# Routing of a two-layer attention and expert kernel done per pair of batches during the attention, its rows scattered to regions of their experts

## The chip, the cores and the metric

The kernel runs on one core of a Trainium2 chip. Times are device microseconds (us) of one execution. The engines are TensorE (PE), VectorE (DVE), ScalarE (ACT), GpSimd (POOL) and SyncE (SP), which only issues DMAs here.

## What is computed

There are two layers over 32 batches of 256 tokens with 128 channels, so 8,192 tokens. Each layer runs attention with 16 heads of 8 channels and then sends each token to two of eight experts. Cut to what matters, the reference is:

```python
h = _layernorm(x, axis=-1) * (1 + ca) + sa
x = x + ga * attention(h)                 # per batch, causal
h = _layernorm(x, axis=-1) * (1 + cb) + sb
# layer 0: router logits, top 2, softmax; pos = rank of the token in its expert,
# counted over all tokens before it (cumsum), keep = pos < C; gelu MLP 128-512-128
# layer 1: logits + gate_b, top 2, softmax; MLP of four matrices per expert
x = x + gb * experts(h)
```

The rank of a token in its expert (layer 0) depends on every token ahead of it.

## The kernel before

Every engine runs its own written-out program, and semaphores join them. For each layer `l` there are four stages.

Attention: `steps` (L266 to L282) goes over steps k from -4 to 35. In step k each engine does pieces for several batches: `stage(n, work)` does `work` for batch k+n. Nine steps ahead of the middle and nine behind it are written out; the middle 22 batches are a hardware loop of two steps each (L278). In layer 0 the VectorE step is roots, `front_slots`, `back_logits`, `back_values`, the two norms, `front_copies`, `back_residual`, `mean_squares`. A GpSimd step in layer 0 is the causal masks (L483), `values`, `front`, `residual` and `back` (L497/L498 scale and shift the normed row `hB` that the router and the experts read). In layer 1 it has in addition `gather_y` (L500 to L513, four indirect DMAs that fetch the layer 0 expert rows of a batch, after two copies of their indices) and `combine_y` (L524 to L528, which adds them to `X`). SyncE stores `hB` to `h_dram`, 128 KB per batch. On TensorE the names are L862/L865 scores, L955/L957 values, L968 `transposed_o`, L992 `transposed_h2`, L998 router; in layer 1 L911/L915 are the scores and L922 to L931 other score products from which VectorE takes maxima (L1281/L1285).

Routing: when the logits of all batches stand in `LG`, VectorE finds both experts of every token, TensorE forms prefix counts with two kinds of matmul, VectorE works out the slot of every token in a list sorted by expert, and then that list is inverted: `factors` on VectorE and `scaled` on ScalarE write one-hot matrices, and `invert` on TensorE multiplies them (16 groups of 8). The result `gat_i` says which token stands in each slot. All of this stands between the last logits and the first expert tile.

Experts: 71 tiles of 256 slots. SyncE loads the weights of the tile's expert (`weights`, L363 to L365) three tiles ahead; GpSimd gathers the 256 rows by two indirect DMAs (L577 in layer 0, L596 in layer 1); TensorE transposes them (L1081), and forms the products L1093 to L1117. In layer 1 GpSimd also scatters the results to the tokens (L605).

At last `final` adds the layer 1 results to `X` and stores it. The order of all work is what is written in the `step` functions.

## Time and profile before

| what | us |
|---|---|
| three runs | 2285.72, 2291.53, 2292.35 (median 2291.53) |
| profiled execution | 2279.61 |
| its span | 2277.8 |

Busy shares of the span are PE 76%, DVE 57%, POOL 54%, ACT 47%. They are averages over stages that differ much; a window inside a stage is to be read instead. A row of a timeline gives the start in the span, the duration, the engine, the line and the operation, and in brackets the idle time of the engine ahead of it and what ended it. Where neighbours are alike, one row stands for them, with the duration of all from first start to last end.

### The profile page before, as it was taken

The numbers are of one execution on the slowest core, as the hardware profiler recorded it, in microseconds if no ns is written. First come the engines' busy times: TensorE is split into PE (matmuls) and PEld (weight loads), VectorE is DVE, ScalarE is ACT, GpSimd is POOL, SyncE is SP. The second block draws the span as 40 slices with busy tenths as digits, with TensorE's granted clock in tenths as the row PEclk, the third lists the DMA queues.
The fourth block names the chain that finished last, engine by engine and source line by source line (L and its number), as shares of the span: only waits on it lengthen the run. The fifth ranks groups of instructions, "written<-read, shape, count | busy, mean of one in ns | idle before, by whom it ended". The sixth has DMA issues, their size and how long they took to land.

```text
span 2277.8 us, 51534 instructions
## 1 busy us (share of the span) xinstructions
PE 1740.1 (76%) x16508; PEld 1239.0 (54%) x16508; DVE 1300.8 (57%) x3722; ACT 1061.7 (47%) x1771; POOL 1231.6 (54%) x1630
## 2 busy tenths in 40 slices
PE   4787787873479999658888888888884559999970
PEld 1455454542258888535555555555552248788860
DVE  6888888877922221145666666666656923333326
ACT  2988889883622222114444444444441623333327
POOL 3555555552045444256676776767631047777760
PEclk6999999996579999959999999999996579999995
DMA  2111111110046666410111111111100046566647
GB/s 59 30 43 40 32 41 41 32 28 17 0 136 180 189 184 187 118 29 25 41 35 38 35 34 37 32 37 32 34 19 11 0 155 193 186 197 192 200 130 222
DMA packets 129848, 186.39 MB, mean 82 GB/s; under 512 B 18379, under 2 KB 102607, under 8 KB 129760
## 3 DMA queue, kind: packets, MB, share of 16 engines
q1 hardware_dynamic: 103328, 145.65, 20.5%
q0 software_dynamic: 17728, 35.43, 6.8%
q10 hardware_dynamic: 8704, 4.20, 0.6%
q8 instruction: 47, 0.77, 0.1%
q14 instruction: 41, 0.34, 0.1%
HBM read 154.73 MB, written 31.39 MB: 82 GB/s over the span
## 4 chain that ended last, share of the span: by engine, by line
PE 40%; DVE 24%; issue 12%; DMA 10%; POOL 7%; ACT 5%; DVEq 1%; ACTq 1%; POOLq 0%; SPq 0%
DMA probs_all<-exp 9%; PE ps L1093 8%; PE ps L1117 5%; PE ps L911 4%; PE ps L1103 4%; DVE QKx L1281 3%; PE ps L931 2%; PE ps L955 2%; POOL yin L513 2%; PE ps L926 2%; PE ps L837 2%; PE ps L915 2%; PE ps L862 1%; PE ps L875 1%; DVE QT L1425 1%
## 5 line engine op out<-in xcount | busy, mean ns | idle before, releaser
L483 POOL TENSOR_SCALAR_AFFINE_SELECT probs_all<-probs_all 128x512 f32<-128x512 f32 (+1 forms) x384 | 303.0, 793 | 316.3 <-ACT probs_all L675 187.2
L1093 PE MATMUL ps<-xT,probs_all 128*128 128x256 f32 x1136 | 284.0, 394 | 47.3 <-DMA probs_all<-exp 28.9
L675 ACT ACTIVATE probs_all<-ps 128x1024 f32<-128x1024 f32 x192 | 196.7, 1024 | 243.3 <-PE ps L911 135.4
L1093 PEld LDWEIGHTS ps<-xT,probs_all 128*128 128x128 f32 x1136 | 207.9, 193 | 89.1 <-issue 44.9
L1457 DVE COPY xT<-ps 128x256 f32<-128x256 f32 x142 | 60.3, 425 | 311.9 <-PE ps L1081 311.9
L1281 DVE TENSOR_REDUCE QKx<-ps 128x4 f32<-128x1024 f32 x128 | 156.9, 1226 | 115.7 <-PE ps L931 112.5
L1117 PE MATMUL ps<-probs_all,tanh 128*128 128x128 f32 x1704 | 214.2, 276 | 1.8 <-DVE yo L1473 1.2
L1117 PEld LDWEIGHTS ps<-probs_all,tanh 128*128 128x128 f32 x1704 | 207.9, 192 | 6.1 <-issue 1.5
L596 POOL DMA_INDIRECT QKx<-h_dram,gat_i x142 | 138.3, 974 | 133.8 <-DVE gat_i L1450 90.8
L672 ACT ACTIVATE probs_all<-tanh 128x1024 f32<-128x1024 f32 x192 | 198.0, 1069 | 0.0
L663 ACT ACTIVATE tanh<-ps 128x1024 f32<-128x1024 f32 x192 | 186.8, 1034 | 20.0 <-PE ps L862 20.0
L765 ACT ACTIVATE tanh<-ps 128x1024 f32<-128x1024 f32 x71 | 72.7, 1024 | 242.1 <-PE ps L1117 220.3
L911 PE MATMUL ps<-QT,KT_all 32*128 32x256 f32 x1024 | 147.8, 405 | 48.0 <-ACT QT L657 24.8
L577 POOL DMA_INDIRECT xg<-h_dram,idx x142 | 136.1, 958 | 80.9 <-POOL idx L573 57.5
L605 POOL DMA_INDIRECT y_dram<-yo,sca_i x142 | 143.3, 1010 | 62.4 <-issue 38.6
L955 PE MATMUL ps<-probs_all,Vx 128*32 128x256 f32 x2048 | 158.2, 404 | 15.2 <-POOL probs_all L483 14.9
L922 PE MATMUL ps<-KT_all,QTa 32*128 32x256 f32 x1024 | 150.3, 412 | 12.4 <-DVE QKx L1281 9.6
L513 POOL DMA_INDIRECT yin<-y_dram,yidx x128 | 123.4, 964 | 57.7 <-issue 29.8
L1285 DVE TENSOR_REDUCE QKx<-ps 128x8 f32<-128x1024 f32 x64 | 78.5, 1226 | 119.7 <-PE ps L931 119.7
L773 ACT ACTIVATE tanh<-ps,probs_all 128x256 f32<-128x256 f32 x142 | 59.6, 471 | 183.2 <-PE ps L1093 183.2
L1103 PE MATMUL ps<-oT,probs_all 128*128 128x256 f32 x568 | 136.2, 383 | 0.1
L911 PEld LDWEIGHTS ps<-QT,KT_all 32*128 32x128 f32 x1024 | 93.4, 187 | 77.7 <-issue 33.2
(215 smaller groups left out, 3713.2 us busy)
## 6 DMA issues: line engine op xcount, KB each, us to landing
probs_all<-exp SPq DMA_DIRECT2D x71, 707.0 KB, 4.3
probs_all<-exp SPq DMA_DIRECT2D x71, 512.0 KB, 4.3
modB<-mod_dram SPq DMA_DIRECT2D x64, 192.0 KB, 3.0
y_dram<-yo SPq DMA_DIRECT2D x71, 128.0 KB, 4.0
modF<-mod_dram SPq DMA_DIRECT2D x64, 128.0 KB, 3.3
h_dram<-hB SPq DMA_DIRECT2D x64, 128.0 KB, 2.9
probs_all<-y_dram SPq DMA_DIRECT2D x32, 256.0 KB, 3.8
X<-x SPq DMA_DIRECT2D x32, 128.0 KB, 2.4
```

Source lines behind the costliest of these rows:

```text
L483: nc.gpsimd.affine_select(out=v, in_=v, compare_op=ALU.is_ge, fill=0.0, base=0, pattern=[[0, v.shape[1]], [1, P]], channel_multiplier=-1). ...
L513: nc.gpsimd.indirect_dma_start(out=yin[b.parity][:, k, t, :], out_offset=None, in_=y_dram[0][:, :], in_offset=bass.IndirectOffsetOnAxis(yi ...
L663: nc.scalar.activation(tanh[f][:, :], ps[:, 2 * f:2 * f + 2, :].rearrange("p a b -> p (a b)"), ACT.Tanh, scale=QK_SCALE / SOFTCAP).then_in ...
L672: nc.scalar.activation(dst, tanh[f][:, :], ACT.Exp, scale=SOFTCAP).then_inc(q["exp_done"][f], 1)
L675: nc.scalar.activation(dst, ps[:, 0:2, :].rearrange("p a b -> p (a b)"), ACT.Exp, scale=QK_SCALE).then_inc(q["exp_done"][f], 1)
L911: last = nc.tensor.matmul(ps[:, i, v * S:(v + 1) * S], KTf[b.parity][rows, 2 * kind + v, 0:P], QTm[b.parity][rows, kind * S:(kind + 1) * S ...
L922: nc.tensor.matmul(ps[:, 2 + i, v * S:(v + 1) * S], QTx[rows, kind_x * S + P:(kind_x + 1) * S], KTf[x.parity][rows, 2 * kind_x + v, :], st ...
L955: last = nc.tensor.matmul(o, v[:, 0, :], probs[f][:, first:first + S], start=f == 0 and kind == 0, stop=False)
L1093: last = nc.tensor.matmul(o[:, f * ST:(f + 1) * ST], we[j.slot(4)][:, f * P:(f + 1) * P], xT[j.phase % 2][:, :], start=True, stop=True)
L1103: last = nc.tensor.matmul(ps[:, 6, g * ST:(g + 1) * ST], we[j.slot(4)][:, at:at + P], hz[j.phase % 2][:, f * ST:(f + 1) * ST], start=f == ...
L1117: last = nc.tensor.matmul(ps[:, bank, s_ * P:(s_ + 1) * P], hid[j.phase % 2][:, h0 + f * ST + s_ * P:h0 + f * ST + (s_ + 1) * P], we[j.slo ...
L1281: ins = V.reduce_max(QKs[:, b.parity, 1, 0, 8 * kind + 4 * half:8 * kind + 4 * half + 4, HD], ps[:, 2:4, :].rearrange("p r (v n) -> p (r v ...
```

## The change

Routing is spread over the attention. In every odd step of a pair VectorE compares the eight logits of each token of a pair of batches with each other (`compare`, `count`: how many experts beat this one), writes one-hot rows of the first and second expert (`choose`), TensorE adds up the counts over the tokens ahead (`prefix`, six small matmuls in bf16), and VectorE reads out rank, row and logit of both choices (`pick`, `place_rows`). The row address is the start of the expert's region in a new DRAM table `x_dram` (8 regions of 8,448 rows) plus the rank; GpSimd scatters each batch's `hB` rows there with four indirect DMAs (`scatter_h`), seven batches behind. `hB` has eight buffers instead of two, and the store to `h_dram` is gone. TensorE's bank 7 now holds the prefix result too, and `transposed_o`, `transposed_h2` and the router wait until VectorE has read it (`ranks_read`).

After the attention a chain of some 13 small operations finds the expert and the first row of each tile. The ends of the regions are filled with empty rows by eight DMAs of 256 rows. The experts' rows come by one plain DMA per tile on SyncE's queue (`rows_in`), each ahead of the weights of the same tile. GpSimd has no gather in the expert stages. In layer 1 a row carries two more numbers, its target and its expert, from which VectorE works out the scatter index of the tile. 2,048 empty rows of each `x_dram` (1 MB each) are written at the start, on SyncE's queue ahead of the first loads of `x`. `gather_y` reads its indices where they stand, without the copies. The loops of the attention are written out, and it has three more steps at its end, in which only the routing's and the scatters' pieces of the last batches stand.

```diff
-for k in range(-4, 5):
-    run(Batch(k // 2, k % 2))
-with eng.Fori(2, NB // 2 - 3) as i:
-    run(Batch(i, 1))
-    run(Batch(i + 1, 0))
-for k in range(NB - 5, NB + 4):
+for k in range(-4, NB + 7):
     run(Batch(k // 2, k % 2))
...
+for l in range(2):
+    sp.dma_start(x_dram[l][E * REGION:ROWS, :].rearrange("(n p) c -> p n c", p=P),
+                 tail[:, 0:W_ROW[l]].unsqueeze(1).to_broadcast([P, E * TB, W_ROW[l]])).then_inc(tail_in, 16)
...
-    def back_stores(b):
-        sp.wait_ge(q["h2_ready"], b.index(1, 1))
-        sp.dma_start(h_dram[l][ds(b.index(S), S), :].rearrange("(t p) c -> p t c", p=P),
-                     hB[b.parity][:, :, :]).then_inc(q["h2_out"][b.parity], 16)
...
+    def rows_in(j):
+        at = sp.value_load(row_at[0:1, ds(j.index(), 1)], min_val=0, max_val=ROWS - ST)
+        wait(sp, q["xT_psum" if l == 0 else "ids_ready"], j.index(1, -3))
+        sp.dma_start(xg[j.slot(4)][:, :, 0:W_ROW[l]],
+                     x_dram[l][ds(at, ST), :].rearrange("(s p) c -> p s c", p=P)).then_inc(q["gathered"][j.slot(4)], 16)
...
     def w_step(j, ahead, up, transposed, mid, down):
         if ahead:
+            rows_in(j.ahead(3))
             weights(j.ahead(3))
...
-        for k in range(2):
-            nc.gpsimd.tensor_copy(yidx[b.parity][:, 2 * k:2 * k + 2],
-                                  slots[:, 1, ds(b.index(2, k * NT), 2)].bitcast(i32)).then_inc(q["yidx_copied"], 1)
-        pool.wait_ge(q["yidx_copied"], b.index(2, 2))
...
+    def scatter_h(b):
+        pool.wait_ge(q["ranked"], RANKED[l] * (b.half + 1))
+        wait(pool, q["rows_out"][b.parity], 64 * b.half)
+        passed(pool, pool_passed)
+        for k in range(2):
+            for t in range(2):
+                nc.gpsimd.indirect_dma_start(
+                    out=x_dram[l][:, :], out_offset=bass.IndirectOffsetOnAxis(slots[l][:, k, ds(b.index(2, t), 1)], 0),
+                    in_=hB[b.index() % NHB][:, t, 0:W_ROW[l]], in_offset=None).then_inc(q["rows_out"][b.parity], 16)
...
             stage(-1, mask, 0, 2)
             stage(-1, mask, 1, 2)
+            stage(-7, scatter_h)
...
             stage(0, mask, 0, 2)
             stage(1, values)
             stage(4, combine_y)
+            stage(-7, scatter_h)
             stage(0, mask, 1, 0)
...
+    def ranks_read(b):
+        pairs = (b.index() + 1) // 2
+        wait(pe, q["ranked"], RANKED[l] * (pairs - 1) + 3 if pairs > 0 else 0)
...
+    def prefix(b):
+        if b.parity == 0:
+            return
+        pe.wait_ge(q["ranking"], RANKING * b.half + 6)
+        wait(pe, q["ranked"], RANKED[l] * (b.half - 1) + 3 if b.half > 0 else 0)
+        if b.plus(1).exists():
+            pe.wait_ge(q["h2T_ready"], b.plus(1).index(1, 1))
+        h_ = hot[b.half % 2]
+        o = ps[:, 7, 384:384 + 96].rearrange("p (j t e) -> p j t e", j=3, t=4)
+        nc.tensor.matmul(o, before[:, :], h_[:, :, 1:5, :], start=True, stop=False)
+        nc.tensor.matmul(o, onesb[:, :], h_[:, :, 0:1, :].to_broadcast([P, 3, 4, E]), start=False, stop=False)
+        for t in range(3):
+            nc.tensor.matmul(o[:, :, t + 1:4, :], onesb[:, :], h_[:, :, t + 1:t + 2, :].to_broadcast([P, 3, 3 - t, E]),
+                             start=False, stop=False)
+        nc.tensor.matmul(o[:, 2], onesb[:, :], region_share[:, :].unsqueeze(1).to_broadcast([P, 4, E]),
+                         start=False, stop=True).then_inc(q["prefix_psum"], 1)
...
         if l == 0:
             stage(0, score_pair, 0)
+            stage(-5, prefix)
             stage(-4, router_logits)
...
             stage(2, transposed_k)
             stage(0, values, 1, 1)
+            stage(-4, prefix)
             stage(-3, router_logits)
             stage(1, transposed_qm)
...
+    def compare(b):
+        if b.parity == 0:
+            return
+        lg, r0 = pair_logits(b), RANKING * b.half
+        wait(dve, q["ranking"], r0)
+        dve.wait_ge(q["logits_ready"], b.index(1, 1))
+        other, own = lg.unsqueeze(2).to_broadcast([P, 4, E, E]), lg.unsqueeze(3).to_broadcast([P, 4, E, E])
+        V.tensor_tensor(beats[:, :, :, 0, :], other, own, ALU.is_gt).then_inc(q["ranking"], 1)
+        V.tensor_tensor(beats[:, :, :, 1, :], other, own, ALU.is_equal).then_inc(q["ranking"], 1)
+    def count(b):
...
+        dve.wait_ge(q["ranking"], r0 + 2)
+        V.tensor_tensor(beats[:, :, :, 1, :], beats[:, :, :, 1, :], earlier[:, :, :].unsqueeze(1).to_broadcast([P, 4, E, E]),
+                        ALU.mult).then_inc(q["ranking"], 1)
+        dve.wait_ge(q["ranking"], r0 + 3)
+        V.reduce_sum(beaten[:, :, :], beats[:, :, :, :, :].rearrange("p t e a f -> p t e (a f)"),
+                     AX.X).then_inc(q["ranking"], 1)
+    def choose(b):
...
+        dve.wait_ge(q["ranking"], r0 + 4)
+        wait(dve, q["prefix_psum"], b.half)
+        h_ = hot[b.half % 2]
+        V.tensor_tensor(h_[:, 0:2, 1:5, :], beaten[:, :, :].unsqueeze(1).to_broadcast([P, 2, 4, E]),
+                        lane[:, 0:2].unsqueeze(2).unsqueeze(3).to_broadcast([P, 2, 4, E]), ALU.is_equal).then_inc(q["ranking"], 1)
+        V.tensor_scalar(h_[:, 2, 1:5, :], beaten[:, :, :], 1.0, None, ALU.is_le).then_inc(q["ranking"], 1)
...
+            V.reduce_sum(hot[1 - b.half % 2][:, :, 0, :], h_[:, :, :, :].rearrange("p j t e -> p j e t"),
+                         AX.X).then_inc(q["ranking"], 1)
+    def pick(b):
...
+        dve.wait_ge(q["prefix_psum"], b.half + 1)
+        if b.plus(1).exists():
+            dve.wait_ge(q["router_psum"], b.plus(1).index(1, 1))
+        wait(dve, q["ranked"], RANKED[l] * b.half)
+        two = hot[b.half % 2][:, 0:2, 1:5, :]
+        o = ps[:, 7, 384:384 + 96].rearrange("p (j t e) -> p j t e", j=3, t=4)
+        first = o[:, 0:2] if l == 0 else expert_no.unsqueeze(1).unsqueeze(2).to_broadcast([P, 2, 4, E])
+        for i, v in enumerate((first, o[:, 2:3].to_broadcast([P, 2, 4, E]), pair_logits(b).unsqueeze(1).to_broadcast([P, 2, 4, E]))):
+            V.tensor_tensor(picked[:, i], two, v, ALU.mult).then_inc(q["ranked"], 1)
+    def place_rows(b):
...
+        r0, tiles_ = RANKED[l] * b.half, slice(4 * b.half, 4 * b.half + 4)
+        dve.wait_ge(q["ranked"], r0 + 3)
+        V.reduce_sum(routes[l][:, 0:3, :, tiles_], picked[:, :, :, :, :], AX.X).then_inc(q["ranked"], 1)
+        dve.wait_ge(q["ranked"], r0 + 4)
+        V.tensor_copy(slots[l][:, :, tiles_], routes[l][:, 1, :, tiles_]).then_inc(q["ranked"], 1)
+        if l == 1:
+            for x in (b.plus(-1), b):
+                V.tensor_copy(hB[x.index() % NHB][:, :, D:D + 2],
+                              routes[1][:, 0:4:3, 0, 2 * x.index():2 * x.index() + 2].rearrange("p s t -> p t s")).then_inc(q["ranked"], 1)
...
             stage(1, front_slots)
             stage(-4, back_logits)
+            stage(-5, pick)
             stage(-1, back_values)
             stage(3, front_norm)
             stage(-2, back_norm)
             stage(1, front_copies)
             stage(-1, back_residual)
+            stage(-4, compare)
+            stage(-4, count)
+            stage(-4, choose)
+            stage(-5, place_rows)
             stage(2, mean_squares)
         else:
...
             stage(-2, back_norm)
             stage(1, maxima, 1, 2)
+            stage(-4, compare)
             stage(1, maxima, 2, 3)
+            stage(-4, count)
+            stage(-5, place_rows)
             stage(-1, back_residual)
-            stage(1, maxima, 3, 6)
+            stage(1, maxima, 3, 4)
+            stage(-4, choose)
+            stage(1, maxima, 4, 6)
             stage(2, copy_k)
             stage(-3, back_logits)
+            stage(-4, pick)
             stage(1, clear_maxima)
...
     def copy_x(j):
...
         V.tensor_copy(xT[j.phase % 2][:, :], ps[:, j.phase % 2, 0:ST]).then_inc(q["xT_ready"], 1)
+        if l == 1:
+            wait(dve, q["scattered"][j.slot(4)], (j.uses(4) - 1) * 32)
+            rows_ = xg[j.slot(4)]
+            V.scalar_tensor_tensor(idx[j.phase][:, :], rows_[:, :, D], eid_f[:, ds(j.index(), 1)], rows_[:, :, D + 1],
+                                   ALU.not_equal, ALU.add).then_inc(q["ids_ready"], 1)
```

On GpSimd in layer 1, after `combine_y` (L528 adds to `X`) and ahead of the mask of the next group, the program of before reads:

```order
L524 TENSOR_TENSOR yin<-yin,G 128x512
L98 REGISTER_ALU
L525 TENSOR_TENSOR ycomb<-yin 128x256
L98 REGISTER_ALU
L526 TENSOR_TENSOR ycomb<-ycomb,modG 128x256
L98 REGISTER_ALU
L528 ISA
L528 TENSOR_TENSOR X<-X,ycomb 128x256
L98 REGISTER_ALU
L483 AFFINE_SELECT probs_all<-probs_all 128x4x128
```

And now:

```order
L529 TENSOR_TENSOR yin<-yin,G 128x512
L530 TENSOR_TENSOR ycomb<-yin 128x256
L531 TENSOR_TENSOR ycomb<-ycomb,modG 128x256
L533 TENSOR_TENSOR X<-X,ycomb 128x256
L543 DMA x_dram<-hB,slots 69632x130 x4
L493 AFFINE_SELECT probs_all<-probs_all 128x4x128
```

Four indirect DMAs now stand between the add to `X` and the mask, and the register instructions of the loop are gone.

On VectorE in layer 0, between `front_copies`/`back_residual` and `mean_squares` of an odd step, seven operations are new:

```order
L1291 TENSOR_TENSOR attn<-ps,modB 128x256
L1315 TENSOR_TENSOR beats<-LG 128x32x8
L1316 TENSOR_TENSOR beats<-LG 128x32x8
L1323 TENSOR_TENSOR beats<-beats,earlier 128x32x8
L1326 TENSOR_REDUCE beaten<-beats 128x32
L1337 TENSOR_TENSOR hot<-beaten,iota_f 128x2x32
L1339 TENSOR_SCALAR hot<-beaten 128x32
L1342 TENSOR_REDUCE hot<-hot 128x3x8
L1227 TENSOR_TENSOR qk<-qkv 128x512
```

The sum of squares (`qk<-qkv`) that followed `attn` directly now waits behind them. In the step after it `pick` and `place_rows` add five more, the first three straight behind the copy of the logits:

```order
L1298 COPY LG<-ps 128x16
L1357 TENSOR_TENSOR picked<-hot,ps 128x64 x2
L1357 TENSOR_TENSOR picked<-hot,LG 128x64
L1280 RECIPROCAL rec<-ps 128x32
L1283 TENSOR_TENSOR y<-ps,rec 128x256
```

The reciprocal of the attention's sums now comes after the three products.

## Rows read from the trace of the kernel before

**Rows 1.** Windows: busy us of each engine (instructions), granted clock, DMA share, GB/s
```profile
240.00:300.00 60.00, 48.45 (x610) 30.46 (x602) 48.99 (x133) 52.85 (x71) 33.83 (x47) 0.91 0.13 39
313.00:320.00 7.00, 6.69 (x87) 4.30 (x88) 6.22 (x22) 5.76 (x8) 4.50 (x5) 0.76 0.25 74
540.00:600.00 60.00, 13.49 (x48) 7.00 (x48) 55.94 (x183) 13.61 (x43) 1.45 (x2) 0.50 0.02 4
720.00:780.00 60.00, 56.27 (x375) 50.51 (x373) 12.32 (x29) 14.34 (x14) 29.53 (x43) 1.00 0.64 187
1260.00:1320.00 60.00, 51.21 (x632) 32.83 (x631) 39.38 (x107) 25.33 (x39) 41.48 (x60) 1.00 0.14 39
```

**Rows 2.** Timeline, VectorE, a layer 0 step: start, us, engine, line, op, [idle <-releaser]
```profile
299.89 0.49 DVE L1225 BATCH_NORM_STATS2 stF<-X 128x6 f32 x2 [0.96 <-DVE ms L1246]
...
308.54 0.60 DVE L1199 TENSOR_SCALAR hF<-X,mvF,roots 128x128 f32 x2
309.34 1.59 DVE L1199 TENSOR_SCALAR hB<-X,mvB,roots 128x128 f32 x2 [0.21 <-DVE hF L1199]
...
314.73 0.49 DVE L1225 BATCH_NORM_STATS2 stF<-X 128x6 f32 x2 [0.28 <-DVE ms L1246]
```

**Rows 3.** Lines, VectorE: busy us in all, mean ns of one
```profile
L1177 DVE TENSOR_TENSOR roots<-roots 128x68 f32<-128x68 f32 (+1 forms) x240 | 53.4, 222 | 8.3
...
L1246 DVE TENSOR_REDUCE ms<-qk 128x64 f32<-128x512 f32 x32 | 22.0, 686 | 1.1
...
L1501 DVE TENSOR_TENSOR probs_all<-probs_all 128x256 f32<-128x256 f32 x32 | 13.6, 425 | 18.9 <-ACT probs_all L794 18.9
```

**Rows 4.** Timeline, TensorE, the same layer 0 step
```profile
303.03 1.15 PE L862 MATMUL ps<-QT,KT_all 32*128 32x256 f32 x16
...
307.03 0.66 PE L968 MATMUL ps<-identf,oT 128*128 128x128 f32 x4 [1.36 <-DVE LG L1313]
...
313.19 0.44 PE L992 MATMUL ps<-identf,hB 128*128 128x128 f32 x2 [1.95 <-DVE attn L1308]
...
315.03 2.09 PE L862 MATMUL ps<-QT,KT_all 32*128 32x256 f32 x16
```

**Rows 5.** Timeline, GpSimd, a layer 1 step
```profile
1311.39 0.63 POOL L483 TENSOR_SCALAR_AFFINE_SELECT probs_all<-probs_all 128x512 f32<-128x512 f32 x1 [3.59 <-ACT probs_all L675]
...
1313.11 1.01 POOL L513 DMA_INDIRECT yin<-y_dram,yidx  x1 [0.82 <-POOL yidx L507]
1314.42 0.94 POOL L513 DMA_INDIRECT yin<-y_dram,yidx  x1 [0.30 <-issue]
...
1325.14 0.64 POOL L483 TENSOR_SCALAR_AFFINE_SELECT probs_all<-probs_all 128x512 f32<-128x512 f32 x1 [0.20 <-POOL X L528]
...
1334.12 0.64 POOL L483 TENSOR_SCALAR_AFFINE_SELECT probs_all<-probs_all 128x512 f32<-128x512 f32 x1 [4.52 <-ACT probs_all L675]
```

**Rows 6.** Timeline, TensorE, the layer 1 step ahead of it
```profile
1304.02 0.64 PE L955 MATMUL ps<-probs_all,Vx 128*32 128x256 f32 x8 [0.80 <-POOL probs_all L483]
1304.59 1.16 PE L926 MATMUL ps<-KT_all,QTa 32*128 32x128 f32 x16
```

**Rows 7.** Timeline, GpSimd, last masks of layer 0
```profile
526.98 2.18 POOL L483 TENSOR_SCALAR_AFFINE_SELECT probs_all<-probs_all 128x1024 f32<-128x1024 f32 x2 [0.23 <-ACT probs_all L672]
```

**Rows 8.** Timeline, VectorE, end of attention in layer 0
```profile
550.64 0.17 DVE L1313 COPY LG<-ps 128x16 f32<-128x16 f32 x1
```

**Rows 9.** Timeline, TensorE, first FFN tile of layer 0
```profile
646.33 0.69 PE L1081 MATMUL ps<-identf,xg 128*128 128x128 f32 x2 [10.46 <-DMA xg<-h_dram,idx]
```

**Rows 10.** Timeline, GpSimd, last masks of layer 1
```profile
1725.45 1.09 POOL L483 TENSOR_SCALAR_AFFINE_SELECT probs_all<-probs_all 128x1024 f32<-128x1024 f32 x1 [1.01 <-ACT probs_all L675]
```

**Rows 11.** Timeline, TensorE, first FFN tile of layer 1
```profile
1846.42 1.19 PE L1093 MATMUL ps<-xT,probs_all 128*128 128x256 f32 x2 [4.51 <-DMA probs_all<-exp]
```

**Rows 12.** DMA issues: queue, count, KB each, us to landing
```profile
X<-x SPq DMA_DIRECT2D x32, 128.0 KB, 2.4
...
KT_all<-mod_dram SPq DMA_DIRECT2D x1, 2048.0 KB, 12.1
```

More of the change, by code:

```diff
@@ L120, in adaln_kernel @@
         mod_dram = dram("mod_dram", [2 * NB, 6 * D])
[L121 removed]
+        x_dram = [dram(f"x_dram{l}", [ROWS, W_ROW[l]]) for l in range(2)]
         y_dram = [dram("y_dram0", [NJ * ST, D]), dram("y_dram1", [2 * N, D])]
@@ L196, in adaln_kernel @@
-        permB = [sb(f"permB{i}", [P, 8, 2, HI], bf16) for i in range(2)]
-        inv = sb("inv", [P, 4, HI])
-        gat_i, sca_i = sb("gat_i", [P, HI], i32), sb("sca_i", [P, HI], i32)
+        beats = sb("beats", [P, 4, E, 2, E])
+        beaten = sb("beaten", [P, 4, E])
+        hot = [sb(f"hot{i}", [P, 3, 5, E], bf16) for i in range(2)]
+        picked = sb("picked", [P, 3, 2, 4, E])
+        routes = [sb(f"routes{l}", [P, 4, 2, NT]) for l in range(2)]
+        slots = [sb(f"slots{l}", [P, 2, NT], i32) for l in range(2)]
@@ L298, in loads @@
             return j.uses(4) + (1 + l * len(range(j.slot(4), NJ, 4)))
-        def gathers(l, j):
-            return j.turn + (1 + (l * len(range(j.phase, NJ, NXG[0])) if j.phase < NXG[0] else 0))
         def place(f, kind, r4):
@@ L1363, in _ @@
-                V.tensor_tensor(top[:, 4, :], top[:, 1, :], top[:, 0, :], ALU.subtract).then_inc(q["onehot_ready"], 1)
+                c.n = 1
+                rows, filled, tiles_f, ends, left = (small[:, i, :] for i in range(5))
+                filled_i = filled.bitcast(i32)
+                dve.wait_ge(q["prefix_psum"], NB // 2 + 1)
+                c.link(V.tensor_copy(rows, ps[:, 5, 0:E]))
+                V.tensor_tensor(tail_at[:, :], rows, region_at, ALU.add).then_inc(q["index_ready"], 1)
@@ new lines, in _ @@
+                c.link(V.tensor_scalar(tiles_f, rows, float(ST - 1), None, ALU.add), V.memset(small[:, 5, :], 1.0))
+                c.link(V.tensor_copy(filled_i, tiles_f))
+                c.link(V.tensor_scalar(filled_i, filled_i, ST.bit_length() - 1, None, ALU.arith_shift_right))
+                c.link(V.tensor_copy(tiles_f, filled_i))
+                c.link(V.tensor_tensor_scan(ends, small[:, 5, :], tiles_f, 0.0, ALU.mult, ALU.add),
+                       V.tensor_scalar(left, tiles_f, -float(ST), float(REGION), ALU.mult, ALU.add))
```

356 lines of the change are left out of this document (137 added, 219 removed).

## The prediction

> **What bounds the kernel now.** I read the windows first, since the stages have different limits [rows 1]. In the attention of layer 0 (240 to 300) PE, DVE and ACT are each busy 48 to 53 of 60 us, so none is idle enough to name. In routing (540 to 600) DVE is busy 55.94 of 60 and everything else waits. In the expert stage (720 to 780) PE is busy 56.27 at full clock. In the attention of layer 1 (1260 to 1320) PE has 51.21 and POOL 41.48.
>
> Then the timelines, to find what sets a step. In layer 0 the DVE step from 299.89 to 314.73 lasts 14.84 us, its idle gaps are short, and its first operation waits only for its own last one [rows 2]: DVE is the ring. PE waits for it twice in the step: 1.36 us for the copy of the logits, 1.95 us for `attn` [rows 4]. In layer 1 POOL runs without a real gap from the mask at 1311.39 to the mask at 1325.14, which is 13.75 us; the rest of the step, to 1334.12, is POOL's two masks and small work and then 4.52 us of waiting for ACT [rows 5]. PE in its turn waits for POOL's mask [rows 6]: mask(1,0), values, scores, maxima, exponential, mask(0,0) is one ring, and POOL's stretch between its two ends counts fully. One step is 22.7 us.
>
> Around the routing: the last logits are copied at 550.64 and the first expert tile is transposed at 646.33, 95.7 us later [rows 8, 9]. POOL's last mask ends at 526.98 + 2.18 = 529.16 [rows 7], 117.2 us ahead of that tile. In layer 1 the last mask ends at 1726.54 and the first expert product begins at 1846.42, 119.9 us later [rows 10, 11].
>
> **The change, part by part, against the profiled time of 2279.6.** The median of the runs shown is 2291.5, 11.9 above; I add the same sum to it.
>
> Start. Two fills of 1 MB stand on SyncE's queue ahead of the first load of `x`. The nearest row is a DMA of 2,048 KB that took 12.1 us, against 2.4 for a load of `x` [rows 12]. The first norm waits for it: +10, bounds 0 (the queues share it out) and +12.
>
> Layer 0 attention. Per pair DVE gains three operations of 128x256 at 0.43, one reduction of 128x512 at 0.69, five products of 128x64 or less at 0.22 and three small ones of about 0.2 [rows 3]: 3.7 us, and with the semaphore gaps of 12 dependent operations (estimated at 0.04 each) 4.15, or 2.08 per batch. DVE is slowed while POOL works: the two `hB` norms take 1.59 against 0.60 for the same two on `hF` [rows 2]. I add a sixth: 2.4 per batch. All of it is on the ring, for the 27 steps from where pairs are routed to the end: +65. The loop's back edge is worth 0.96 against 0.28 at the head of a written-out step [rows 2]; over 11 turns −7. POOL's four scatters per batch cost four times 0.94 + 0.30 [rows 5], about 5.2 us, beside 33.8 of 60 busy [rows 1]: a step has 6.7 us free, so they fit, at nothing; were they ahead of a mask that PE waits for, each step would lose up to 5.2. Bounds +30 (half the DVE work falls into its waits) and +95.
>
> The clock. The PE wait of 1.95 us is followed by the same 16 matmuls at 2.09 us that took 1.15 before it [rows 4], and the window of 313 to 320 has a granted clock of 0.76, that of the stage 0.91 [rows 1]. The new DVE pieces sit ahead of what `transposed_o` and `transposed_h2` wait for (through `ranks_read` also), so both waits grow to 3 or 4 us in an odd step, and I expect a fall to 1.2 GHz in most pairs instead of some. A fall costs at least 0.94 [rows 4]; at 0.7 per step that reaches the ring, +18, bounds 0 and +25.
>
> Layer 0 routing. The inversion goes. What is left after the last masks is POOL's own queue: the batch that is scattered lies seven behind, so seven batches of 5.3 us, 37 us, stand behind 529.16, with some 7.5 us of its other pieces and waits between, 2.4 for the last rows to land and 2.4 for the plain load [rows 12], which comes to 49.4. The short DVE chain, two operations of 128x568 at an estimated 0.75 (from 0.69 for 512 [rows 3]) among its 13, lies beside it. So 117.2 becomes 49.4: −68, bounds −60 and −80.
>
> Expert stages. POOL's gathers vanish, but PE is busy 56.27 of 60 with the weights arriving as before [rows 1]; 3.73 in 60 is the most that can be had, 6% of about 300 us per layer, 19. I take −6 for each layer, −12 in all; the other bound is +10 each, if the row loads, which stand ahead of the weights on SyncE's queue, delay them.
>
> Layer 1 attention. `gather_y` loses two copies and the 0.82 us behind them [rows 5]: −0.8 in a step, since 0.30 stays. In the first four steps, which POOL bounds alone, −5 in all. From there `scatter_h` stands ahead of mask(1,0), inside the 13.75 us stretch, 5.2 per step. +4.4 a step on 25 steps is +110. `prefix` on PE (six matmuls in a pair) is ahead of the transposes that ACT and the scores wait for, some 0.2 per step, and cancels against the loop's back edge. DVE's additions fall into its waits: 39.38 of 60 busy [rows 1]. Bounds +60 and +125.
>
> Clock in layer 1. PE's wait for the mask, 0.80 now [rows 6], grows to about 5 us in each step. After it come exactly the ring's own pieces, values at 0.64 and 16 score matmuls at 1.16 [rows 6]. At 1.2 GHz these cost up to 1.8 more; I take 1.4 on 25 steps: +35, bounds 0 and +60.
>
> Layer 1 routing. As above, from the last mask: 119.9 becomes 49.4, −71; the weights are issued earlier and are hidden. Bounds −60 and −80.
>
> The sum is +10 +65 −7 +18 −68 −12 −5 +110 +35 −71 = +75. On the profiled time 2354.6, on the median 2366.
>
> **Rivals.**
> 1. The clock stays. A granted clock of 1.00 in the whole window of layer 1 [rows 1] shows that short waits do no harm; if those of 5 us also don't, both clock terms go: 75 − 53 = +22, or 2313. Against it is the fall after 1.95 us [rows 4].
> 2. The scatter is absorbed, the case on the other side. POOL waits 4.52 us a step before mask(0,0) [rows 5]. If PE and ACT run far enough ahead during the scatter, so that this wait shrinks instead, the ring gets only 0.8 of the 4.4 a step: −90, and PE no longer waits long, −35. 75 − 125 = −50, or 2241. It decides once 2 us or more of the 4.4 are absorbed and the clock holds. Against it: the wait is for ACT, whose exponential follows from mask(1,0) itself, so it moves with it.
> 3. Weights late. If SyncE's load of a row address and the row DMA push the weights of each tile by 0.4 us, 142 tiles give +57: 2423. For it speaks that PE's 6% of idle time leaves little slack [rows 1]; against it, that weights are issued three tiles ahead.
> 4. Slow descriptors. In this trace an indirect DMA takes 0.94 to 1.01 us of POOL, with DVE busy two thirds of the time [rows 1, 5], and none is held up. If scatters beside the new DVE work took twice that, layer 1 would get four more microseconds per step, +100: 2466. By the Trainium skill, page "SBUF — State Buffer", section on the two separate sides of SBUF, the descriptors of a DMA that GpSimd issues cannot be written while VectorE runs a two-port operation; copies and casts of that kind are among the new ones. The trace of before doesn't show such a hold.
>
> **How the numbers follow.** The forecast, both clock terms in, gets 0.50. Rival 1 gets 0.24, rival 2 gets 0.14, rival 3 0.06 and rival 4 0.02; 0.04 is left for a cause that I don't see. Runs within 0.3% (7 us) can't be told from no change by a measurement of this kernel. The forecast's own range is 2325 to 2405, from its bounds in quadrature. Rival 2 is faster, and so is a small part of rival 1, whose own range of 25 us to each side touches zero: faster 0.17, within 0.3% 0.06, slower 0.77. The range from 2260 to 2410 leaves out about half of rivals 2, 3 and 4 and the ends of the others.
>
> **What would show it.** In the profile after, layer 0 steps of about 17 to 18 us whose DVE row `beats` follows `attn` at once; layer 1 steps of about 27 to 28 us with four scatters ahead of mask(1,0), and a PE wait of 5 us for that mask; granted clocks below 0.9 in both attention windows; first expert tiles some 50 us after the last mask; expert tiles of the same length. I would be wrong if POOL's wait before mask(0,0) shrinks by what the scatter takes, if the layer 1 clock stays at 1.00, or if DVE in layer 0 has gaps into which the comparisons went.

## The result and the profile after

The changed kernel takes 2381.91 us (median of four runs, 2374.35 to 2384.93) against 2291.49 (2285.72 to 2292.35) before: ratio 1.0396, 95% interval 1.0366 to 1.0425, slower. The forecast was 2366, with a range of 2260 to 2410. The profiled execution took 2384.93 with a span of 2383.0, so 105.2 above the span of before; the medians differ by 90.4. The parts below are made against the spans.

| part | before | after | difference | forecast |
|---|---|---|---|---|
| start, to the first statistics | 22.7 | 32.4 | +9.7 | +10 |
| layer 0 attention, to the last mask | 506.5 | 574.0 | +67.5 | +76 |
| last mask to first expert tile | 117.2 | 51.1 | −66.1 | −68 |
| layer 0 expert tiles, first to last | 296.8 | 276.4 | −20.4 | −6 |
| layer 1 attention, first statistics to the last mask | 758.9 | 944.3 | +185.4 | +140 |
| last mask to first expert product | 119.9 | 56.3 | −63.6 | −71 |
| layer 1, first expert product to the last transposed tile | 355.8 | 348.1 | −7.7 | −6 |

The stages themselves vary a little. In the five other kernels below whose layer 1 attention is the changed kernel's, it takes 934.8 to 939.2 us, so some 5 to 10 of the +185.4 belong to this execution. The layer 0 expert stage takes 273.4 to 280.5 us in the eight others whose expert work is the same.

The two windows that answer to [rows 1], of the changed kernel, with the same columns, and the expert stage between them:

```profile
240.00:300.00 60.00, 41.69 (x520) 26.32 (x524) 53.67 (x134) 42.33 (x58) 41.95 (x53) 0.91 0.12 39
720.00:780.00 60.00, 58.93 (x397) 53.42 (x396) 12.74 (x30) 15.36 (x15) 0.00 (x0) 1.00 0.67 201
1260.00:1320.00 60.00, 47.85 (x468) 30.35 (x462) 33.65 (x83) 18.13 (x27) 39.30 (x48) 0.78 0.13 32
```

In layer 0 the granted clock is 0.91 as it was; VectorE is busier (53.67). In the expert stage PE has gone from 56.27 to 58.93, and in layer 1 the clock has gone from 1.00 to 0.78 and every engine is less busy: this is where the time went. The GpSimd timeline of a layer 1 step, which answers to [rows 5]:

```profile
1290.54 0.63 POOL L493 TENSOR_SCALAR_AFFINE_SELECT probs_all<-probs_all 128x512 f32<-128x512 f32 x1 [7.85 <-ACT probs_all L653]
...
1304.49 1.05 POOL L543 DMA_INDIRECT x_dram<-hB,slots  x1 [0.88 <-POOL X L533]
1305.85 0.97 POOL L543 DMA_INDIRECT x_dram<-hB,slots  x1 [0.30 <-issue]
...
1309.37 0.64 POOL L493 TENSOR_SCALAR_AFFINE_SELECT probs_all<-probs_all 128x512 f32<-128x512 f32 x1
...
1322.19 0.64 POOL L493 TENSOR_SCALAR_AFFINE_SELECT probs_all<-probs_all 128x512 f32<-128x512 f32 x1 [8.44 <-ACT probs_all L653]
```

From mask(0,0) at 1290.54 to mask(1,0) at 1309.37 is 18.83 us, 13.75 before: four scatters at 0.98 and 0.30 with the gap ahead, less the index copies. The larger surprise is the second half, from mask(1,0) to the next mask(0,0): 12.82 us, where it was 1334.12 − 1325.14 = 8.98. TensorE in that half, and windows of it and behind it:

```profile
1310.06 0.93 PE L925 MATMUL ps<-probs_all,Vx 128*32 128x256 f32 x8 [4.25 <-POOL probs_all L493]
1310.92 2.08 PE L896 MATMUL ps<-KT_all,QTa 32*128 32x128 f32 x16
...
1318.83 2.08 PE L881 MATMUL ps<-QT,KT_all 32*128 32x256 f32 x8 [0.78 <-ACT QT L635]
```

```profile
1309.00:1316.00 7.00, 5.94 (x42) 3.40 (x43) 1.99 (x2) 0.00 (x0) 4.65 (x7) 0.59 0.29 60
1316.00:1322.00 6.00, 5.22 (x30) 3.75 (x31) 4.25 (x27) 1.60 (x3) 0.00 (x0) 0.50 0.03 9
1322.00:1330.00 8.00, 7.74 (x92) 5.31 (x96) 5.18 (x9) 4.30 (x9) 6.63 (x9) 0.88 0.13 33
```

After a wait of 4.25 us for the mask, the same pieces that took 0.64, 1.16 and, for the eight matmuls of 256 columns, 1.13 us before now take 0.93, 2.08 and 2.08, and the granted clock is 0.59 and then 0.50, the lower of its two levels (1.2 GHz), all the way to the next mask(0,0) at 1322.19. It comes back within 1322 to 1330, where the window reads 0.88. On the mean of the 21 steps with a gather and a scatter, the first half grew from 13.86 to 18.65 us and the second from 8.52 to 12.23.

The layer 0 VectorE step, which answers to [rows 2], and the TensorE piece that it waits for, which answers to [rows 4]:

```profile
323.64 0.49 DVE L1208 BATCH_NORM_STATS2 stF<-X 128x6 f32<-128x128 f32 x2 [0.17 <-DVE ms L1229]
...
332.10 0.36 DVE L1280 RECIPROCAL rec<-ps 128x32 f32<-128x32 f32 x1 [1.27 <-PE ps L939]
...
339.43 0.49 DVE L1208 BATCH_NORM_STATS2 stF<-X 128x6 f32<-128x128 f32 x2 [0.17 <-DVE ms L1229]
```

```profile
330.98 1.08 PE L939 MATMUL ps<-identf,oT 128*128 128x128 f32 x4 [5.09 <-DVE picked L1357]
```

This step of 15.79 us, with the picks, follows one of 19.6 us with the comparisons in it. TensorE waits 5.09 us for the picks. Over 22 middle steps VectorE is busy 15.8 us of a mean step and idle 2.2; in the kernel before, with its loops written out, it was 13.2 and 2.0. So nearly all of what a step grew is VectorE's own work.

The end of each attention, answering to [rows 7, 9, 10, 11]:

```profile
604.29 2.13 POOL L493 TENSOR_SCALAR_AFFINE_SELECT probs_all<-probs_all 128x1024 f32<-128x1024 f32 x2
```

```profile
657.56 0.69 PE L1052 MATMUL ps<-identf,xg 128*128 128x128 f32 x2 [24.31 <-DMA xg<-x_dram]
```

```profile
1901.56 1.09 POOL L493 TENSOR_SCALAR_AFFINE_SELECT probs_all<-probs_all 128x1024 f32<-128x1024 f32 x1 [1.69 <-ACT probs_all L653]
```

```profile
1958.93 1.65 PE L1064 MATMUL ps<-xT,probs_all 128*128 128x256 f32 x3 [0.52 <-DVE xT L1462]
```

51.1 us in layer 0 and 56.3 in layer 1 from the last mask to the tile; 49.4 had been forecast for both.

### The profile page after: what moved, and what is told of

Read it like the earlier page. It is cut to its first block and busy times, and to the rows that moved or that the text cites. A ratio compares the mean times of both kernels' runs of the same rounds, so it can differ in the third digit from the quotient of the medians.

```text
span 2383.0 us, 47392 instructions
## 1 busy us (share of the span) xinstructions
PE 1796.3 (75%) x16438; PEld 1286.2 (54%) x16438; DVE 1326.2 (56%) x3550; ACT 982.6 (41%) x1515; POOL 1191.7 (50%) x1467
## 5 line engine op out<-in xcount | busy, mean ns | idle before, releaser
L543 POOL DMA_INDIRECT x_dram<-hB,slots x256 | 255.1, 997 | 92.6 <-issue 61.5
L518 POOL DMA_INDIRECT yin<-y_dram,y_slots x128 | 123.3, 963 | 331.7 <-DMA y_dram<-yo 295.1
L925 PE MATMUL ps<-probs_all,Vx 128*32 128x256 f32 x2048 | 180.5, 449 | 116.2 <-POOL probs_all L493 116.0
L587 POOL DMA_INDIRECT y_dram<-yo,idx x142 | 139.6, 983 | 235.7 <-issue 201.4
L1064 PEld LDWEIGHTS ps<-xT,probs_all 128*128 128x128 f32 x1136 | 207.1, 192 | 64.9 <-issue 35.5
L881 PE MATMUL ps<-QT,KT_all 32*128 32x256 f32 x1024 | 174.6, 463 | 44.6 <-ACT QT L635 24.8
L892 PE MATMUL ps<-KT_all,QTa 32*128 32x256 f32 x1024 | 160.4, 435 | 12.2 <-DVE QKx L1264 8.8
L881 PEld LDWEIGHTS ps<-QT,KT_all 32*128 32x128 f32 x1024 | 112.7, 220 | 81.0 <-issue 58.0
L925 PEld LDWEIGHTS ps<-probs_all,Vx 128*32 128x32 f32 x2048 | 48.3, 116 | 183.9 <-POOL probs_all L493 142.9
L635 ACT ACTIVATE QT<-ps 128x512 f32<-128x512 f32 x32 | 19.1, 598 | 308.8 <-PE ps L845 308.8
```

The source lines that it names most:

```text
L543: nc.gpsimd.indirect_dma_start(out=x_dram[l][:, :], out_offset=bass.IndirectOffsetOnAxis(slots[l][:, k, ds(b.index(2, t), 1)], 0), in_=hB[ ...
L881: last = nc.tensor.matmul(ps[:, i, v * S:(v + 1) * S], KTf[b.parity][rows, 2 * kind + v, 0:P], QTm[b.parity][rows, kind * S:(kind + 1) * S ...
L892: nc.tensor.matmul(ps[:, 2 + i, v * S:(v + 1) * S], QTx[rows, kind_x * S + P:(kind_x + 1) * S], KTf[x.parity][rows, 2 * kind_x + v, :], st ...
L925: last = nc.tensor.matmul(o, v[:, 0, :], probs[f][:, first:first + S], start=f == 0 and kind == 0, stop=False)
L1064: last = nc.tensor.matmul(o[:, f * ST:(f + 1) * ST], we[j.slot(4)][:, f * P:(f + 1) * P], xT[j.phase % 2][:, :], start=True, stop=True)
```

## The experiments

All are timed against the kernel before on the same chip; ratios have their 95% interval.

**Scatters at the end of the layer 1 step.**

```diff
                         stage(4, combine_y)
-                        stage(-7, scatter_h)
                         stage(0, mask, 1, 0)
...
                         stage(0, mask, 1, 2)
+                        stage(-7, scatter_h)
```

> The changed kernel with one line moved: in layer 1 GpSimd issues the four scatters of a batch at the end of its step, behind mask(1,2), where the changed kernel's trace has 7.9 to 8.4 us of waiting for ScalarE, instead of between combine_y and mask(1,0). Theory (the scatter stands inside the ring's GpSimd stretch, and the long wait it gives TensorE lowers the clock for the return): the stretch from mask(0,0) to mask(1,0) falls from 18.8 to 13.4 us, TensorE's wait for mask(1,0) from 4.25 to under 1 us, the granted clock of the layer 1 attention returns to 1.00, the return from mask(1,0) to the next mask(0,0) from 12.8 to about 9 us; a step falls from 31.0 to 22.5 to 24 us (GpSimd is nearly full), and the kernel to 2382 - 25 x 7.5 = about 2195. Rival (GpSimd's total work or VectorE's added work bounds layer 1, wherever the scatter stands): a step stays above 28 us and the kernel above 2310.

Measured: 2209.97 us, ratio 0.9666 (0.9640 to 0.9692), now faster than the kernel before. The 21 steps with a gather and a scatter take 22.78 us each (30.87 in the changed kernel, 22.35 before). The GpSimd timeline:

```profile
1500.58 0.63 POOL L493 TENSOR_SCALAR_AFFINE_SELECT probs_all<-probs_all 128x512 f32<-128x512 f32 x1 [0.20 <-POOL X L533]
...
1505.11 1.05 POOL L543 DMA_INDIRECT x_dram<-hB,slots  x1 [0.16 <-issue]
...
1510.00 0.65 POOL L493 TENSOR_SCALAR_AFFINE_SELECT probs_all<-probs_all 128x512 f32<-128x512 f32 x1
...
1522.84 0.63 POOL L493 TENSOR_SCALAR_AFFINE_SELECT probs_all<-probs_all 128x512 f32<-128x512 f32 x1 [0.20 <-POOL X L533]
```

From mask(1,0) to mask(0,0) is 9.42 us with four scatters in it, and GpSimd has no wait left. A window of the same kernel shows the clock back at 1.00:

```profile
1260.00:1320.00 60.00, 51.29 (x645) 33.03 (x645) 47.02 (x124) 26.96 (x40) 50.84 (x63) 1.00 0.15 39
```

TensorE's wait for mask(1,0), 4.6 us on the mean of the 21 steps in the changed kernel, is gone. The layer 1 attention falls from 944.3 to 774.0 us (758.9 before), so the place of the scatter makes some 170 of the 185 us lost there; GpSimd's total and VectorE's additions account for 15 at most.

**TensorE kept busy through its wait.**

```diff
+                def keep_busy(b):
+                    for _ in range(10):
+                        nc.tensor.matmul(ps[:, 6, S:2 * S], tail[:, 0:P], wqkv_sb[:, 1, 0:2 * P], start=False, stop=False)
...
+                        stage(0, keep_busy)
                         stage(0, values, 1, 0)
```

> The changed kernel, and in layer 1 TensorE does ten more matmuls of 128x256 (zeros times a constant, added to a sum that they leave as it is) in each step just ahead of values(1,0), where it now waits 4.25 us for the mask. Everything else is as in the changed kernel; the scatter stays in the ring. Theory (the lower clock alone makes the return from mask(1,0) to mask(0,0) 12.8 instead of 9.0 us): granted clock near 1.00 in the layer 1 attention, return 9 to 9.5 us, step 27.5 to 28 us, kernel about 2382 - 25 x 3.4 = 2297. Rival (the return is longer because of VectorE's and TensorE's added routing work, or of contention): the clock goes up and the return stays above 12 us, kernel 2370 or above; the filler itself costs at most its overhang.

Measured: 2330.25 us, ratio 1.0218 (1.0192 to 1.0244). TensorE:

```profile
1508.80 4.48 PE L970 MATMUL ps<-wqkv_sb,tail 128*128 128x256 f32 x20
1513.92 0.64 PE L925 MATMUL ps<-probs_all,Vx 128*32 128x256 f32 x8 [0.65 <-POOL probs_all L493]
1514.49 1.16 PE L896 MATMUL ps<-KT_all,QTa 32*128 32x128 f32 x16
```

```profile
1500.00:1560.00 60.00, 53.08 (x593) 35.87 (x591) 37.62 (x96) 22.83 (x34) 45.31 (x57) 1.00 0.12 34
```

The pieces are back at 0.64 and 1.16 and the clock at 1.00. GpSimd's own half step behind mask(1,0):

```profile
1513.23 0.64 POOL L493 TENSOR_SCALAR_AFFINE_SELECT probs_all<-probs_all 128x512 f32<-128x512 f32 x1
...
1521.42 0.63 POOL L493 TENSOR_SCALAR_AFFINE_SELECT probs_all<-probs_all 128x512 f32<-128x512 f32 x1 [3.82 <-ACT probs_all L653]
```

It is 8.19 us, 4.6 less than in the changed kernel. On the mean of the 21 steps this half falls from 12.23 to 8.40 us, while the other, with the scatter in it, stays (18.65 and 18.64); the whole step falls from 30.87 to 27.06. So of the 8.52 us by which a step grew, 3.8 are the lower clock and 4.7 the scatter and the prefix. The kernel lies above the expected 2297 because the fill-in work stands in all 32 steps, also in those that had no wait to fill: the steps ahead of the 21 grew by 24.8 us and those behind by 5.7.

**The 1 MB fills behind the attention.**

```diff
-            for l in range(2):
-                sp.dma_start(x_dram[l][E * REGION:ROWS, :]...
...
                 steps(sp, step)
+                sp.dma_start(x_dram[l][E * REGION:ROWS, :]...
```

> The changed kernel with each 1 MB fill of empty rows issued on SyncE's queue behind the attention of its layer, instead of both ahead of the first loads of x. Theory (the start is late by the fills): the first statistics start at 22.7 as in the kernel before instead of 32.4 us, the later stages keep their lengths, since the fill lands while the last scatters are made: 2382 - 10 = 2372. Rival (the fill in the new place delays the first rows of the experts by its own 6 us or more in each layer): 2382 to 2386.

Measured: 2361.65 us, ratio 1.0343 (1.0326 to 1.0360). The first statistics start at 22.9 us. In ratios the step is 1.0396 − 1.0343 = 0.0053, or 12 us; the forecast had +10 for the start. In the traces the start is 9.5 us shorter and the layer 0 attention 3 us longer; the layer 1 attention is 9.5 us shorter, within what it varies by.

**Loops written out, alone.** The kernel before, with `for k in range(-4, NB + 4)` in place of the loop.

> The kernel before with its attention loops written out and nothing else changed. Theory (a back edge costs 0.7 us on VectorE's ring in layer 0 and little in layer 1): -7 in layer 0, 0 to -5 in layer 1, kernel 2279 to 2285 against 2291.5. Rival (written-out code costs time of its own in fetching instructions): no change or slower.

Measured: 2277.55 us, ratio 0.9969 (0.9954 to 0.9984), 7 us. The layer 0 step goes from 15.30 to 15.20 on the mean of 22, layer 1 from 22.35 to 22.25: the back edge costs less than the 0.68 by which the wait at the head of a step differed, which was partly made up later in the step.

**Gathers added back to the layer 0 expert stage.**

```diff
+                if l == 0:
+                    for j in range(NJ):
+                        wait(pool, q["xT_psum"], j - 2)
...
+                            nc.gpsimd.indirect_dma_start(
+                                out=spare[:, j % 4, s_, :], out_offset=None, in_=x[:, :],
```

> The changed kernel, and in the expert stage of layer 0 GpSimd issues two indirect gathers of 128 rows of x (128 KB together) per tile into a buffer that nothing reads, paced by the tiles as the gathers of the kernel before were. The layer 0 expert stage went from 296.8 us (first to last transposed tile) to 276.4 with the change, more than the 6 us forecast. Theory (the gathers' transfers slowed the weights, which PE waits for): with gathers it goes back up, to 290 to 297 us, the weights' DMAs land in 4.2 instead of 3.7 us, kernel about 2382 + 17 = 2399. Rival (the row loads' place on SyncE's queue and the earlier rows are what helped, whatever GpSimd transfers beside): 276 to 280 us, kernel 2382 to 2386.

Measured: 2387.56 us, ratio 1.0431 (1.0403 to 1.0459), whose interval overlaps that of the changed kernel. The stage takes 282.7 us, 6.3 more; the theory had 14 to 20, the rival 276 to 280. Since the stage takes up to 280.5 us in kernels that leave it alone, of these 6.3 us only 2 are beyond doubt. The step that the theory rests on failed: with the gathers the weights still land in 3.7 us. TensorE's first products in the window 665 to 930, before and in this run:

```profile
L1093 PE MATMUL ps<-xT,probs_all 128*128 128x256 f32 x496 | 122.4, 390 | 18.9 <-DMA probs_all<-exp 14.3 <-issue 3.5
```

```profile
L1077 PE MATMUL ps<-xT,probs_all 128*128 128x256 f32 x522 | 127.4, 387 | 11.4 <-issue 7.9 <-DMA probs_all<-exp 2.2 <-DVE xT L1475 0.5
```

Their waits for the weights were 14.3 us before; they are 2.0 in the changed kernel and 2.2 here. That wait is most of what the stage gained, and these gathers don't bring it back.

**Logits and picks ahead of the roots, layer 0.**

```diff
                         step_roots(b, 0)
+                        stage(-4, back_logits)
+                        stage(-5, pick)
                         step_roots(b, 1)
                         stage(1, front_slots)
-                        stage(-4, back_logits)
-                        stage(-5, pick)
```

> The changed kernel with back_logits and pick moved in layer 0's VectorE step from behind the roots (some 5 us of small operations) and front_slots to ahead of the roots. No work is added or taken. Theory (TensorE's wait of 5.1 us before transposed_o in an odd step, 3.5 in an even one, is for these two; it lowers the clock and then makes VectorE wait 0.9 to 1.3 us for the transposes): TensorE's wait falls under 2 us, the granted clock of the layer 0 attention rises from 0.91 to 0.97 or more, VectorE's wait vanishes, a pair falls from 35.9 to about 33.5 us, kernel about 2382 - 14 x 2.4 = 2348. Rival (VectorE's own work is the ring and its waits only move to another place): a pair stays at 35.5 to 36 us, kernel within 8 us of 2382.

Measured: 2356.37 us, ratio 1.0289 (1.0261 to 1.0316). The 22 middle steps fall from 17.99 to 17.26, a pair from 36.0 to 34.5, between the theory's 33.5 and the rival's 35.5. But the window of the stage says:

```profile
240.00:300.00 60.00, 47.74 (x548) 30.04 (x542) 53.10 (x152) 47.29 (x63) 45.41 (x56) 0.83 0.16 48
```

The clock did not rise, it fell from 0.91 to 0.83, and the steps are shorter nevertheless. TensorE's long wait is split into several of 2 us:

```profile
381.56 0.22 PE L977 MATMUL ps<-hot,before 128*128 128x96 bf16 x1 [2.02 <-DVE hot L1339]
...
396.37 0.41 PE L964 MATMUL ps<-identf,hB 128*128 128x128 f32 x2 [2.16 <-DVE routes L1364]
```

VectorE's idle time did not fall either: of a mean step it is 2.2 us before the move and 2.1 after it. Its wait for the transposes fell from 0.96 to 0.31 us, but a new one of 0.67 for the router's product took its place. What fell is its busy time, from 15.8 to 15.2 us a step, and two small operations at the head of the roots give all of it (`roots<-mvF` from 0.52 to 0.16 us on the mean, `roots<-ms` from 0.49 to 0.21). Rows of the changed kernel, GpSimd's masks and VectorE's operations:

```profile
340.48 2.13 POOL L493 TENSOR_SCALAR_AFFINE_SELECT probs_all<-probs_all 128x1024 f32<-128x1024 f32 x2
```

```profile
340.86 0.73 DVE L1144 TENSOR_SCALAR roots<-mvF 128x2 f32<-128x2 f32 x1
...
341.57 1.09 DVE L1144 TENSOR_SCALAR roots<-ms 128x64 f32<-128x64 f32 x1
```

And in this run, behind the masks:

```profile
401.19 0.16 DVE L1144 TENSOR_SCALAR roots<-mvF 128x2 f32<-128x2 f32 x1
```

The operation on two elements takes 0.73 us where it begins under a mask, and 0.16 where it does not. Between 200 and 480 us, 12 of 30 such operations (`roots<-mvF` and `roots<-ms`) were drawn out in the changed kernel, every one of them to 0.05 us behind the end of a mask; here it is 1 of 32. So in layer 0 the lower clock doesn't show in VectorE's ring, and by these rows the move paid because the small operations no longer begin under GpSimd's masks; no run moves them alone.

**The three moves together**, and then two attempts to shorten the full GpSimd step of layer 1.

> The changed kernel with three moves together: the layer 1 scatters at the end of GpSimd's step, the 1 MB fills behind the attention, the layer 0 logits and pick ahead of the roots. Theory (the three act in different stages and add up): 2210 - 12 - 34 = about 2164 if the third acts as its theory says, 2198 if it does nothing.

Measured: 2184.25 us, ratio 0.9536 (0.9510 to 0.9563), between the two forecasts. The single steps of the ratios, (1.0396 − 0.9666) + 0.0053 + (1.0396 − 1.0289) = 0.089, would give 0.9506, so the three add up to within 0.003, some 7 us.

```diff
-                        stage(1, values)
...
+                    nc.scalar.activation(Vx[b.parity][:, :, :, 0:HD], ...
+                        stage(1, spread_values)
```

> The same three moves, and in layer 1 the copy of the values (0.40 us per batch) is done by ScalarE behind copy_y instead of by GpSimd. GpSimd has no idle time left in a layer 1 step once the scatters stand at its end. Theory (GpSimd's work is then the step, 22.45 us): the step falls by 0.4 us, 25 steps give -10 against the kernel with the three moves. Rival (the ring mask(1,0), scores, exponential, mask(0,0) is as long as GpSimd's work): no change to 3 us.

Measured: 2187.12 us, ratio 0.9552 (0.9527 to 0.9577). No gain: GpSimd's 0.4 us turned into a wait for ScalarE (1.07 us ahead of mask(0,0) in one step, 0.73 in the next), as the rival said.

```diff
                         stage(0, mask, 0, 0)
-                        stage(4, gather_y)
+                        stage(4, gather_y, 1)
...
                         stage(-7, scatter_h)
+                        stage(5, gather_y, 0)
```

> The kernel with the three moves and the values copied by ScalarE (2187.1 us, layer 1 step 22.7), and in layer 1 two of the four gathers of a batch go from behind mask(0,0) to the end of the step before, behind the scatters. In that kernel GpSimd waits 0.7 to 1.1 us for ScalarE ahead of mask(0,0), so both GpSimd's work (some 21.7 us) and the ring over mask(1,0) are near the step. Theory (the ring is what binds, and its GpSimd stretch loses two gathers, 2.5 us, of which the full GpSimd gives back 1.6 to 2): step 21.7 to 22, kernel 2162 to 2172. Rival (GpSimd's wait goes, and what it did in it before now stands in the way of mask(0,0)): 2184 to 2192.

Measured: 2192.70 us, ratio 0.9593 (0.9562 to 0.9624). The 21 steps go from 22.83 to 23.37 us: six DMAs in a row now stand ahead of mask(0,0), which the rival had said (2184 to 2192).

**Weights ahead of rows on SyncE's queue.**

```diff
-                        rows_in(j.ahead(3))
                         weights(j.ahead(3))
+                        rows_in(j.ahead(3))
```

> The changed kernel with SyncE's two pieces per expert tile swapped, in both layers: the weights of tile j+3 are issued before the rows of tile j+3 instead of behind them. With the gathers added back, the layer 0 expert stage had gone from 276.4 to 282.7 us only, of 296.8 before. Theory (the rows' load ahead of it delays each weights DMA past the store of the results before it, where it lands in 3.7 instead of 4.2 us, and that is most of the remaining 14 us): the weights land in about 4.2 us again and the layer 0 expert stage goes to 285 to 295 us, kernel 2392 to 2400. Rival (the place on the queue does nothing, something else made the stage shorter): 274 to 279 us, kernel 2378 to 2386.

Measured: 2910.27 us, ratio 1.2725 (1.2681 to 1.2769); both were far off. TensorE and SyncE in the layer 0 expert stage:

```profile
735.32 0.44 PE L1052 MATMUL ps<-identf,xg 128*128 128x128 f32 x2 [2.85 <-DMA xg<-x_dram]
```

```profile
737.72 0.35 SPq L369 DMA_DIRECT2D probs_all<-exp  x1
738.90 0.38 SPq L363 DMA_DIRECT2D xg<-x_dram  x1
```

A weights DMA waits until TensorE has done with the products of the tile whose buffer it takes. The row load behind it, whose own buffer has been free for long, now waits too, is issued 1.18 us behind the weights, and TensorE waits for its landing in each tile, 2.7 us on the mean of 60. TensorE's program has the next products behind those transposes, and the next weights wait for these products, so the wait stands in a ring. The weights themselves land in 3.3 us, not in the 4.2 of the theory. A tile takes 479.3 / 70 = 6.85 us instead of 276.4 / 70 = 3.95; the layer 1 stage grows from 348.1 to 683.3.

**Layer 0 scatters ahead of two masks.**

```diff
                         stage(-1, mask, 1, 2)
-                        stage(-7, scatter_h)
...
                         stage(3, front)
+                        stage(-7, scatter_h)
                         stage(0, mask, 0, 1)
```

> The changed kernel with the layer 0 scatters moved in GpSimd's step from behind mask(0,2), mask(1,2) to behind front, ahead of mask(0,1) and mask(1,1); no work is added or taken. The prediction put the layer 0 scatter at nothing in its old place, since it stands where TensorE waits for no mask, and said that ahead of such a mask a step would lose up to 5.2 us. Theory: the masks come 3 to 5 us later, TensorE waits for them, and a layer 0 step grows by 2 to 4 us, kernel 2382 + 50 to 110 = 2430 to 2490. Rival (VectorE is the ring in layer 0 and GpSimd has room wherever it scatters): kernel within 8 us of 2382.

Measured: 2419.53 us, ratio 1.0593 (1.0557 to 1.0629). The mean of 22 steps goes from 17.99 to 20.36, within the theory's 2 to 4 us; the kernel lies 10 us below the 2430 that it gave:

```profile
400.23 1.94 PE L925 MATMUL ps<-probs_all,Vx 128*32 128x256 f32 x16 [3.20 <-POOL probs_all L493]
```

TensorE waits 3.2 us per step for GpSimd's mask, and VectorE's idle time grows from 2.2 to 5.8 us a step. So GpSimd's room in layer 0 is real, but only where the scatter stood.

**Logits ahead of the roots in the kernel before**, loops written out.

> The kernel before with its loops written out (2277.6 us) and with back_logits moved in layer 0's VectorE step ahead of the roots and front_slots, as in the run that moved it in the changed kernel (2356.4 against 2382). Theory (transposed_o waits for the logits to be copied, VectorE then waits some 0.75 us for the transposes): VectorE's step falls by 0.5 to 0.9 us in 30 steps, kernel 2251 to 2262. Rival (without pick in front of it, the wait is too short to matter, and the gain was the changed kernel's alone): 2272 to 2283.

Measured: 2259.07 us, ratio 0.9895 (0.9862 to 0.9927), against 0.9969 for the loops alone. The mean step goes from 15.20 to 14.57. Here too VectorE's idle time stays (2.0 and 2.1 us a step) while its busy time falls from 13.2 to 12.5. So the loss was already there before the change, and again it is in operations drawn out, not in the wait that the theory named.

## Why the prediction came out as it did

The forecast of 2366 missed the median by 16 us and the sum by 30 (+75 for +105 between the spans). The layer 1 attention took 45 us more than its terms and the layer 0 expert stage 14 less, so errors of both signs are in the total. Point by point:

- **Start**: +9.7 for +10, and gone when the fills were moved.
- **Layer 0 attention**: +67.5 for +76. VectorE was the ring, and the comparisons, counts and picks are on it in full: 2.69 us more per step. Against the kernel before with its loops written out, its busy time grew by 2.6 us a step and its idle time by 0.2. The written-out loops, −7 in the sum, took 4.0 us off this stage. Within this, the clock term of +18 is not borne out. TensorE's waits did become long (5.09 for 3 to 4), but the window's clock stayed at 0.91 where below 0.9 was named, VectorE's wait for the transposes did not grow (1.00 and 0.96 us a step), and the run with the logits early had a lower clock and shorter steps. What stands in its place is a little more VectorE work than the 2.4 a step of the sum. The scatter at nothing held, and so did its condition: ahead of a mask it costs 2.4 per step.
- **Routing**: −66.1 for −68, and −63.6 for −71. GpSimd's queue of scatters was the last thing, as said; in layer 1 it took 7 us longer than forecast, which no run here divides further.
- **Expert stages**: −20.4 for −6 in layer 0, a term mis-sized: I took a third of what PE's idle share allowed, and all of it came, since the weights did not arrive "as before": TensorE's wait for them went from 14.3 to 2.0 us in the window 665 to 930. They land in 3.7 us by the median, 4.2 before. With gathers added back 6.3 us return. But neither that landing time nor TensorE's wait for the weights comes back with them, so what shortened the wait is open: the added gathers read other rows, of `x`, and had no index copy, so they aren't the old ones to the letter.
- **Layer 1 attention**: +185.4 for +140, the step of the sum that failed. Its mechanism was as put: scatter inside the stretch, TensorE's wait, then the lower clock. The scatter gave 4.7 per step for 4.4 (its price of 5.2 was put high: four times 0.94 + 0.30 is 4.96). But I counted 25 steps, and it is 21: in the last four the scatter takes the place of the gather that has ended (22.4 us, about as before). The clock term was 1.4 per step, 35 in all; the fill-in run shows 3.8, or 80. I had priced only the first two pieces after the wait, 0.64 and 1.16; the clock stayed at its lower level over the whole return of 12.8 us, with the transposes and the next scores in it too. The two misses are of opposite sign: four steps fewer took away some 23 us, and the clock on the other 21 added 50. So a layer 1 step is 30.9 us, where 27 to 28 had been named.
- **Index copies**: −5 for the first four steps was nearly nothing, 1.2.

Rival 1 (the clock stays) is refuted by the trace for layer 1 and half right for layer 0. Rival 2 (the scatter is absorbed) fell where the change put it, and became true when the scatter was moved by half a step: GpSimd's wait ahead of mask(0,0) took all of it. Rival 3 did not come: the weights got no slower. For rival 4, most of the 256 scatters took 0.95 to 1.06 us of GpSimd with VectorE at work beside it, as the gathers did before, so it is refuted as a price. But 13 took over 1.1 us. Ten in layer 0 took 1.28 to 1.29 us, each begun under the last 0.4 us of the same VectorE product:

```profile
393.42 1.22 DVE L1227 TENSOR_TENSOR qk<-qkv 128x512 f32<-128x512 f32 x1
```

```profile
394.25 1.29 POOL L543 DMA_INDIRECT x_dram<-hB,slots  x1 [0.16 <-issue]
```

One took 1.78 us beside two products of 128x1024. The Trainium skill, "SBUF — State Buffer", section on the two separate sides of SBUF, describes a hold of GpSimd's descriptors by two-port operations on VectorE; none of the copies and casts that the prediction had in mind stood over these rows, and whether the same hold draws them out is not shown. They cost some 4 us in all, on an engine with room.

## What to carry to other kernels

Find the stretch of an engine that lies on the ring, and put new work of that engine outside it: the same four DMAs cost 8 us a step in one place and nearly nothing half a step later. When a wait of TensorE grows from under 1 to over 4 us, price all its work up to where a trace shows the clock back, here 13 us, at the lower clock, not just the first pieces; if there is no trace of it yet, bound the term by the whole return. When small operations of one engine take several times their usual time, compare their ends with those of another engine's long operation beside them, before you blame a wait. And on an in-order queue a transfer whose buffer is free goes ahead of one that has to wait.
